# Graph attention passes: node work planned by single tiles instead of chunks of up to four

## The edit

The plan of each pass now gives a step one tile of 128 nodes. "take" stands at the start of VectorE's step, "den" behind the second add in the middle of the step and ahead of the scaling of the gathered rows, and "fuse" and "gate" or "out" follow on TensorE and ScalarE within the same step. VectorE's last operation of a tile ("late": the gate product in pass 0, the add of x in pass 2) stands at the start of the next step. The 16 products of the tile are made in the step after its chain, and the split of its scores in the step after that. Nodes that are not ready in the loop form one last chunk for the tail. By the new plan the chains of tiles 0 to 21 run in steps 3 to 25, and tiles 22 to 24 are the last chunk. The products of tiles 0 to 20 run in the loop and those of tiles 21 to 24 in the tail. By the old plan pass 0 has the products of tiles 0 to 15 in the loop (steps 9 to 24), pass 1 those of tiles 0 to 16, and the chains of the last two chunks (two and three tiles) end in the tail of every pass.

```diff
@@ -1381,46 +1381,40 @@
 
 
 
-    chain_of = ["den", "fuse"] + ["gate"] * (l == 0) + ["out"] * (l == LAYERS - 1)
     with_tiles, n_steps = l < LAYERS - 1, NG // RING
-
-    def tiles_of(q):
-        return list(range(CS[q][0], CS[q][0] + CS[q][1])) if with_tiles else []
-
-    kinds, takes, tiles, splits = ([[] for _ in range(n_steps + 1)] for _ in range(4))
-    pending, waiting = [(kind, q) for q in range(len(CS)) for kind in chain_of], []
-    for step in range(n_steps):
-        if waiting:
-            t = waiting.pop(0)
-            tiles[step].append(t)
-            splits[step + 1].append(("split", t))
-        if pending:
-            kind, q = pending[0]
-            first = -(-(ready_after(CS[q]) - 1) // RING) + 1
-            if kind != "den" or step >= first:
-                pending.pop(0)
-                if kind == "den":
-                    takes[step - 1].append(("take", q))
-                kinds[step].append((kind, q))
-                if kind == chain_of[-1]:
-                    waiting += tiles_of(q)
-
-    def drain(split, pending, waiting):
-        order = list(split)
-        while pending or waiting:
-            if pending:
-                kind, q = pending.pop(0)
-                order += [("take", q)] * (kind == "den") + [(kind, q)]
-                if kind == chain_of[-1]:
-                    waiting += tiles_of(q)
-            if waiting:
-                t = waiting.pop(0)
-                order += [("tile", t), ("split", t)]
-        return order
-
-    tail = drain(splits[n_steps], pending, waiting)
-    redo = drain([], [(kind, q) for q in range(len(CS)) for kind in chain_of], [])
-    return kinds, takes, tiles, splits, tail, redo
+    closing = {0: ["gate", "late"], LAYERS - 1: ["out", "late"]}.get(l, [])
+    chains, tiles, splits = ([None] * (n_steps + 1) for _ in range(3))
+    t = 0
+    for step in range(1, n_steps):
+        if t < NTABLE and RING * (step - 1) + 1 >= ready_after((t, 1)):
+            chains[step] = (t, 1)
+            if with_tiles:
+                tiles[step + 1], splits[min(step + 2, n_steps)] = t, t
+            t += 1
+    chunks = [(u, 1) for u in range(t)] + ([(t, NTABLE - t)] if t < NTABLE else [])
+
+    def whole(c):
+        return [(kind, c) for kind in ["take", "den", "fuse"] + closing]
+
+    def tiles_of(c):
+        return [(kind, u) for u in range(c[0], c[0] + c[1]) for kind in ("tile", "split")] if with_tiles else []
+
+    tail = []
+    if chains[n_steps - 1] and closing:
+        tail.append(("late", chains[n_steps - 1]))
+    if tiles[n_steps - 1] is not None:
+        tail.append(("split", tiles[n_steps - 1]))
+    if t < NTABLE:
+        tail += whole(chunks[-1])[0:2]
+    if tiles[n_steps] is not None:
+        tail += [("tile", tiles[n_steps]), ("split", tiles[n_steps])]
+    if t < NTABLE:
+        tail += whole(chunks[-1])[2:] + tiles_of(chunks[-1])
+    redo = []
+    for c in CS:
+        redo += whole(c) + tiles_of(c)
+    splits[n_steps] = None
+    return chains, tiles, splits, tail, redo, chunks
 
 
 def attend_layer(nc, n, l, table, er_table, table_next, er_next, flag_table, x_table, w_rel, ht, ht_next, out):
...
@@ -1627,7 +1627,7 @@
                         mm.then_inc(er_done, 1)
 
                 def step(i, p, first, final):
-                    new_tiles = now(tiles, i, p)
+                    new_tiles, chain = now(tiles, i, p), now(chains, i, p)
                     pe.wait_ge(x_ready, i * 2 + (p + 2))
                     pe.wait_ge(cut, i * 2 + (p + 2))
                     for j in range(TPG):
@@ -1635,6 +1635,8 @@
                     t.then_inc(x_turned, 1)
                     for t in new_tiles:
                         quarter(t, 0)
+                    for c in chain:
+                        node("den", c)
                     if not first:
                         multiply(*before(i, p), 2)
                     pe.wait_ge(grown, i * 2 + (p + 1))
@@ -1648,13 +1650,16 @@
                     t.then_inc(back, 1)
                     if not first:
                         multiply(*before(i, p), 3)
-                    for kind, q in now(kinds, i, p):
-                        node(kind, q)
+                    for c in chain:
+                        node("fuse", c)
                     for t in new_tiles:
                         quarter(t, 1)
                     multiply(i, p, 0)
                     for t in new_tiles:
                         quarter(t, 2)
+                    for c in chain:
+                        for kind in closing:
+                            node(kind, c)
                     if not final:
                         turn_hot(*after(i, p), 0)
                     multiply(i, p, 1)
@@ -1675,8 +1680,9 @@
                 def quarter(t, u):
                     i = times.next("tile") if u == 0 else times.of["tile"] - 1
                     if u == 0:
-                        q_done = 1 + next(k for k, c in enumerate(CS) if c[0] <= t < c[0] + c[1])
-                        pe.wait_ge(chunk_done, q_done + len(CS) * (i >= NTABLE))
+                        again = i >= NTABLE
+                        q_done = 1 + next(k for k, c in enumerate(CS if again else chunks) if c[0] <= t < c[0] + c[1])
+                        pe.wait_ge(chunk_done, q_done + len(chunks) * again)
                         if i == 0:
                             pe.wait_ge(loaded, 16)
                             pe.wait_ge(turned_w, 2)
...
@@ -1763,25 +1769,29 @@
                         else:
                             for t in new_tiles:
                                 keep_quarter(t, 2)
+                            for c in chain:
+                                node("gate", c)
                     keep_turned(RING - 1)
 
                 def step(i, p, first, final):
-                    new_tiles = now(tiles, i, p)
+                    new_tiles, chain = now(tiles, i, p), now(chains, i, p)
                     for t in new_tiles:
                         keep_quarter(t, 0)
                     act.wait_ge(cut, i * 2 + (p + 3))
                     nc.scalar.activation(ex[:, :], ex[:, :], ACT.Exp).then_inc(grown, 1)
                     act.wait_ge(gap, i * 4 + (2 * p + 2))
                     nc.scalar.activation(fac[:, p, :, :], diff[:, p, :, :], ACT.Exp).then_inc(fac_ready, 1)
-                    for kind, q in now(kinds, i, p):
-                        node(kind, q)
+                    for c in chain:
+                        node("fuse", c)
                     for t in new_tiles:
                         keep_quarter(t, 1)
                     if final:
                         for t in new_tiles:
                             keep_quarter(t, 2)
+                        for c in chain:
+                            node("gate", c)
                     else:
-                        look_up(*after(i, p), new_tiles)
+                        look_up(*after(i, p), new_tiles, chain)
                     for t in new_tiles:
                         keep_quarter(t, 3)
                         keep_scores(t)
...
@@ -1878,6 +1888,11 @@
 
                 def step(i, p, first, final):
                     link = Link(dve, link_c, i * (2 * KC) + p * KC)
+                    for c in now(chains, i, p, 1):
+                        node("late", c)
+                    for c in now(chains, i, p):
+                        dve.wait_ge(added, i * 8 + (4 * p + 1))
+                        node("take", c)
                     groups = bass.ds(i * (2 * RING) + p * RING, RING)
                     for s in range(RING):
                         part.arrived(dve, RING * p + s, i)
@@ -1902,6 +1917,9 @@
                     v.tensor_scalar(ends[:, 1, :], n.gmask[:, :], fwd[:, GE - 1:GE], None, ALU.mult).then_inc(ends_ready, 1)
                     if not first:
                         add(*before(i, p), 2)
+                    for c in now(chains, i, p):
+                        dve.wait_ge(added, i * 8 + (4 * p + 3))
+                        node("den", c)
                     dve.wait_ge(back, i * 2 + (p + 2))
                     scale(i, p, 0)
                     w = ex_ps.rearrange("p t s h -> p s t h")
@@ -1934,11 +1952,8 @@
                         build(*after(i, p), 3)
                     scale(i, p, 3)
                     add(i, p, 0)
-                    nodes = now(kinds, i, p) + now(splits, i, p) + now(takes, i, p)
-                    if any(kind in ("take", "den") for kind, q in nodes):
-                        dve.wait_ge(added, i * 8 + (4 * p + 1 + RING))
-                    for kind, q in nodes:
-                        node(kind, q)
+                    for t in now(splits, i, p):
+                        node("split", t)
 
                 def finish(i, p):
                     for s in range(1, RING):
@@ -1958,9 +1973,9 @@
                         link(v.tensor_tensor(er_rest[:, :], er_rest[:, :], er_parts[:, :, 1], ALU.subtract))
```

(43 more changed lines are left out.)

## The computation

```python
for l in range(3):
    ht = einsum('nd,rdo->nro', h, W_rel[l])               # 16 products per node
    h_rel = segment_sum(ht[src, etype], dst) + h @ W_loop[l] + b_rel[l]
    z = (h @ W_gat[l]).reshape(n, 4, 32)
    el, er = sum(z * attn_l[l], -1), sum(z * attn_r[l], -1)
    e = leaky_relu(el[src] + er[dst], 0.2)
    ex = exp(e - segment_max(e, dst)[dst])
    alpha = ex / segment_sum(ex, dst)[dst]
    h_gat = segment_sum(alpha * z[src], dst) + b_gat[l]
    hc = concatenate([h_rel, h_gat], 1) @ W_fuse + b_fuse
    if l == 0:
        hc = hc * sigmoid(concatenate([hc, mean_weight], 1) @ W_gate + b_gate)
    h = relu(hc)
return x + h
```

## Where the time went without the edit

| quantity | value |
|---|---|
| median of 3 runs | 4321.77 us (4316.73 to 4327.12) |
| profiled execution, its own time | 4321.64 us |
| its span in the trace | 4319.9 us |
| busy PE / DVE / ACT / POOL | 2707.6 / 2286.1 / 866.7 / 2786.9 us |
| attention gathers, first and last start | 2378.0 and 4267.8 us |
| granted TensorE clock, mean | 0.808 of full speed |

### Its profile

One profiled execution on the slowest core, in us unless ns is written; L12 is line 12 of the kernel. 1 busy time (PEld: TensorE's weight loads), 2 busy tenths in 40 slices (PEclk: granted clock), 3 DMA queues, 4 the chain that ended last, 5 costly groups with the idle time before them and its releaser, 6 DMA issues. The chain is left out here.

```text
span 4319.9 us, 51342 instructions
## 1 busy us (share of the span) xinstructions
PE 2707.6 (63%) x15601; PEld 2090.5 (48%) x15601; DVE 2286.1 (53%) x5882; ACT 866.7 (20%) x1429; POOL 2786.9 (65%) x2930
## 2 busy tenths in 40 slices
PE   0565564566656666456664578887378887277776
PEld 0455553444434544334442466664366665166665
DVE  2333334444445545223342677874477776278776
ACT  0000000000000010011121224444124444222221
POOL 0677775777767777477771777770577773377773
PEclk9778786777778788667676789999689999678888
DMA  2211211112112122124343446665345664344442
GB/s 69 59 55 55 58 57 41 55 56 58 56 46 58 57 58 62 37 82 129 106 168 112 132 110 193 203 202 199 91 109 184 202 201 175 138 111 111 109 113 65
DMA packets 211989, 451.67 MB, mean 105 GB/s; under 512 B 110273, under 2 KB 130289, under 8 KB 202043
## 3 DMA queue, kind: packets, MB, share of 16 engines
q0 software_dynamic: 113152, 261.74, 22.4%
q10 hardware_dynamic: 14748, 106.26, 6.3%
q1 hardware_dynamic: 83774, 79.92, 5.5%
HBM read 277.80 MB, written 169.90 MB: 104 GB/s over the span
## 5 line engine op out<-in xcount | busy, mean ns | idle before, releaser
L1538 POOL DMA_INDIRECT att_g<-g_table,c_i x1248 | 1205.1, 966 | 767.8 <-issue 370.0
L647 POOL DMA_INDIRECT conv_g<-h_table,c_src x832 | 788.9, 948 | 300.0 <-issue 238.4
L680 PE MATMUL conv_sums<-conv_oh,conv_g 128*128 128x256 f32 x1664 | 563.3, 498 | 405.0 <-DMA conv_g<-h_table,c_src 376.9
L680 PEld LDWEIGHTS conv_sums<-conv_oh,conv_g 128*128 128x128 f32 x1664 | 389.2, 245 | 575.4 <-DMA conv_g<-h_table,c_src 481.4
L1603 PE MATMUL att_ps<-att_oh,att_g 128*128 128x128 f32 x2496 | 606.5, 328 | 59.6 <-DVE acc L1872 43.1
L1604 PE MATMUL att_ps<-att_oh,att_g 128*128 128x128 f32 x2496 | 528.8, 297 | 0.0
L647 POOL DMA_INDIRECT mean_g<-h_table,c_src x416 | 395.7, 951 | 173.7 <-issue 165.7
L1603 PEld LDWEIGHTS att_ps<-att_oh,att_g 128*128 128x128 f32 x2496 | 434.1, 214 | 143.2 <-issue 118.0
L647 POOL DMA_INDIRECT rel_g<-m_table,c_i x416 | 394.2, 948 | 163.8 <-issue 162.6
L1604 PEld LDWEIGHTS att_ps<-att_oh,att_g 128*128 128x128 f32 x2496 | 426.8, 214 | 0.0
L682 PE MATMUL mean_sums<-mean_oh,mean_g 128*128 128x128 f32 x832 | 221.9, 359 | 219.1 <-DMA mean_g<-h_table,c_src 208.6
(11 more groups left out here) (319 smaller groups left out, 4246.8 us busy)
## 6 DMA issues: line engine op xcount, KB each, us to landing
g_table<-att_st ACTq DMA_DIRECT2D x24, 2080.0 KB
g_table<-x ACTq DMA_DIRECT2D x24, 2080.0 KB
g_table<-rel_st SPq DMA_DIRECT2D x12, 2080.0 KB
g_table<-acc SPq DMA_DIRECT2D x12, 2080.0 KB, 8.5
att_g<-g_table,c_i POOLq DMA_INDIRECT x1248
conv_g<-h_table,c_src POOLq DMA_INDIRECT x832, 2.5
mean_g<-h_table,c_src POOLq DMA_INDIRECT x416, 2.5
rel_g<-m_table,c_i POOLq DMA_INDIRECT x416, 2.4
```

What stands on the lines that cost most here:

```text
L647: pool.indirect_dma_start(self.g[:, b, j, :], None, self.table, bass.IndirectOffsetOnAxis(ap=self.idx[:, t:t + 1], axis=0)).then_inc(part. ...
L680: ins = mm(self.ps[:, s, 0:2 * WIN], self.g[:, b, j, :], self.oh[:, k, j, :, :].rearrange("p a w -> p (a w)"), start=first, stop=last)
L1538: pool.indirect_dma_start(g[:, k, j, :], None, table, bass.IndirectOffsetOnAxis(ap=n.c_i16[:, t:t + 1], axis=0)).then_inc(part.got[k], 16)
```

## Measured

Run time went up by 1.1%.

The kernel after takes 4368.76 us (median of four runs, 4366.36 to 4371.59), against 4320.35 us for the kernel before: ratio 1.011, 95% interval 1.0093 to 1.0128. It is 48 us slower, and lies outside the range of the prediction.

The account below looks back on a forecast made before the run. The prediction took GpSimd's gathers to bound the loop and serial work the tail. Tails -75 us, added product steps +11 and mid-step chains +40 summed to -24 us, giving 4298 us, range 4264 to 4338.

Parts of the forecast that it names:

- 0.6 us a step beyond what GpSimd's pace hides: In the loop, mid-step chains and reciprocal ahead of the scaling were to add 0.6 us a step, 40 us over 66 steps.
- the gathers' pace of 20.2 us: In the loop, GpSimd's 16 gathers, each 966 ns plus about 0.3 us of issue, were to set a step of about 20.2 us.
- The ring: In loop steps with table products, VectorE, TensorE and ScalarE form a cycle with little slack; such steps take about 21.2 us.
- The other side: In the loop, mid-step denominators delay every chain step by 1.5 us, none hidden: 4357 us; slower by over 0.2% had chance 0.18.
- the old bursts of denominators: In the old loop, within the slower case: the vanishing chunk bursts had been absorbed by the eight gather buffers.
- The tails: Behind the loops, nine fewer tiles' products (58 us) and one chunk chain fewer per pass (17 us) were to give back 75 us.
- the terms of the forecast: In the tails: 6.47 us per tile's products removed, and a chunk chain of 8.6 us in pass 2, 4 us each in passes 0 and 1.
- The added product steps: In the loop, nine more steps carrying table products were to cost 1.2 us each, 11 us.

## Looking back

### Why the prediction was wrong

**The main cause.** The change moved the denominators of a tile (1.95 us of VectorE: maximum, reciprocal, copy, product) from the end of the step, where VectorE waits for TensorE's look-up anyway, to the middle, between the second add and the scaling that TensorE's multiplies wait for. With single tiles kept but the denominators back at the end of the step in passes 1 and 2 (and with them "fuse" and "out", which need them), those loops fell from 563.4 and 548.2 us to 516.9 and 509.0 us, 85.7 us together, and the kernel took 4283.9 us, 0.9922 of the kernel before. Pass 0, left as it was, took 576.8 and 581.1 us. In the other direction, the old kernel with only its denominators moved to the middle went from 4314 to 4394 us. So neither the small tiles nor the number of instructions made the kernel slower, but the place of one stage.

**The step that failed: "0.6 us a step beyond what GpSimd's pace hides", 40 us in 66 steps.** I named the right operations, and took it for granted that the gathers' pace of 20.2 us hides about two thirds of them. It hides nothing. Without the 0.95 us reciprocal the three loops became 67.0 us shorter, 1.06 us for each of the 63 chain steps in them, so VectorE's time at that place counts in full. With the denominators at the end, pass 2 gained 1.9 us and pass 1 2.2 us for each chain step, against the 0.6 forecast. The ring from the look-up over the scans, the exponential, the scaling and the multiplies to the next look-up is itself as long as 16 gathers: I estimate 20.2 us in pass 2 (steps of 22.1 less the 1.95), and in the old kernel with its denominators in the middle no step of pass 2 was shorter than 20.0 us, though GpSimd had run ahead. Two limits stood side by side, and the profile before showed only that GpSimd was at one of them. From its windows, 79 gathers in 100 us against 76, I read that the ring was near, and still gave it slack.

**The other side was named.** The strongest way to a slower kernel was put as 1.5 us in every chain step with nothing hidden, 4357 us, and slower had a chance of 0.18; the chain steps of pass 2 cost 1.9 us and the time was 4369 us. The mechanism was there, with the smaller chance. That its time came near is in part luck: it had the loops 110 us longer (101.6 measured) and the tails 75 us shorter (55.7 measured), and it took the old bursts of denominators as absorbed, while a burst made its step 1.9 us longer in pass 2. What spoke for it in the profile before was the timeline of that step: 5.31 us of denominators at its end lengthened it by 1.9 us only, because about 3.4 us went into the wait for the look-up. A price read off such a step is the price at that place, and doesn't move along with the work.

**The tails.** I forecast 75 us back; 55.7 came: 30.9, 20.2 and 4.6 in passes 0, 1 and 2, where the terms of the forecast make 36, 30 and 9. A tile's products, counted at 6.47 us, took 6.75 us in pass 0 after. In pass 0 the chain of the last chunk, which now stands between the first tile left over and the next, adds 3.3 us (10.02 us instead of 6.75). The loop's last step now has denominators of its own ahead of the tail: in pass 2 the last add ends 16.7 us after the last exponential, against 15.0 before, and what follows it became 6.3 us shorter (25.5 to 19.2), not 8.6. In pass 1 the last two tiles took 8.0 us each, at a mean granted clock of 0.79 of full speed (1.00 is the upper of its two levels, 2.4 GHz); with the denominators at the end they took 6.5 us each at 1.00. That is 3 us of pass 1's miss, and it belongs to the clock of that execution and not to the plan. The rest of pass 1's miss is not taken apart.

**The added product steps.** I charged 1.2 us for each of nine more steps with table products, 11 us, from the slower windows of pass 0. The reading was off in itself: 76 gathers in 100 us make a step of 21.05 us, 0.9 over 20.2 and not 1.2. And the products are not what the window showed. In the kernel before, the four steps of pass 0 with products but no "den", "fuse" or "gate" took 20.2 to 20.9 us. With the denominators at the end, pass 1's steps with products took 20.7 us, against 20.3 in pass 2 without them. So products cost about 0.4 us, and the rest of what I read in those windows was chunk denominators and gates in the same steps.

**The account.** Against the versions with the denominators at the end in the same passes, the mid-step position cost 39.2 us in pass 2, 46.5 in pass 1 and 28.9 in pass 0 (there with the gate's place): 114.6 us, each pass good to some 4 us, as far as the unchanged pass 0 differed between two kernels. Without it the loops of the new plan differ from the old ones by -8.1, -19.0 and +14.1 us in passes 2, 1 and 0. A single tile's denominators fit into the wait (1.50 us of it were left in a step of pass 2), and the burst of four tiles did not; pass 0 is the exception. The tails give -55.7. The sum is 114.6 - 13.0 - 55.7 = 45.9 us, the difference of the spans. With the denominators at the end in all passes the new plan took 4252.0 us, against 4324.5 us for the old kernel beside it (0.9835). So a real gain in the tails was lost to the position of one stage.

The Trainium skill's page "Perfetto Trace Analysis", section "Identifying the Most-Contended Engine", has the engine with the highest occupancy optimized first. The trace doesn't bear out that occupancy decides here: from 3840 to 4240 us VectorE was busy 311.4 us before and 301.1 us after, with TensorE and GpSimd less busy as well, and the kernel was slower (311 and 292 gathers in that stretch). The same page's advice under "Optimization Strategy", to look at what ends the gaps on an engine, does agree with it: the multiplies' idle time rose from 59.6 to 134.4 us, 80.6 of it ended by VectorE's `att_exd`.

What stays open: pass 0's remaining 14 us over the old loop with the denominators at the end. Its table loads were taken away only in the kernel with the denominators in the middle. Open too is what part of the 85.7 us in passes 1 and 2 the new place of "fuse" and "out" had. It can't be much: without the reciprocal the steps of pass 2 were 0.7 us longer than with the denominators at the end, and of pass 1 1.1 us, with 1.00 us of denominators still in the middle.

### What to carry to other kernels

When small work is moved inside a pipelined loop, find for each engine the place where it waits in every step, and put the work there, not where its input is first ready; here 1.95 us cost next to nothing at one place (steps of 20.3 us against 20.2) and 1.9 us a step at another. Before giving a step slack because one engine sets the pace, add up the dependency ring through all engines: if a step right behind a delayed one isn't shorter than the pace, as none was shorter than 20.0 us here, there is no slack. Judge the position and the size of the pieces apart: with the denominators at the end the smaller pieces made two of the three loops shorter than the old ones, by 8.1 and 19.0 us.

### What was not expected of the hardware

Two functions of ScalarE in one step cost more than their own time. With the gate run for every tile instead of every chunk, a table load of 1283 ns stood ahead of each of the 22 gates in pass 0's loop and another ahead of the following exponential. Using the gate's value without its sigmoid took all of them away, and pass 0's loop went from 576.8 to 561.1 us, 0.75 us for each gate, so, as the loads take 2.57 us a gate, most of them lay in idle time. The Trainium skill, page "ScalarE: Activation LUTs", section "What ACT_TABLE_LOAD costs", gives about 1283 ns for the load, and the trace agrees exactly. It adds about 1380 ns of drain for every switch. The trace shows no such gap: the load starts 0.02 us behind the end of the instruction before it, ends at 2783.90 us, and the sigmoid starts at 2783.92. All 44 loads of the kernel after have 0.02 us ahead of them, and 35 of them 0.01 us behind them; where more lies behind, the next instruction waited for another engine, but for one gap of 0.06 us.

A reciprocal of VectorE over 128 partitions took 0.95 us for 128 columns and 3.35 us for 512, which is 6.25 ns for each further column; the copies of the same sizes took 0.23 and 0.43 us. It is half of a tile's denominators.
